# Two-layer decoder, one core: all keys and values of the cross-attention made at the front, six groups' of them parked in HBM

## The chip, the core and the metric

The kernel runs on one core of one Trainium2 chip. The metric is the device time of a whole execution in microseconds (us). The core has TensorE (PE, with its weight loads as PEld), VectorE (DVE), ScalarE (ACT), GpSimd (POOL) and SyncE (SP, which issues the DMAs); each runs its own instructions strictly in order and waits for others at semaphores. Matmul results lie in eight banks.

## The reference

The input x has 16 sequences of 128 rows of 256 numbers, and a context of the same shape. Six blocks follow each other, each with a layer norm behind its residual. In the order of the computation:

```python
x = _layernorm(x + _L0_attn_ref(x, ...))             # causal attention, one head
x = _layernorm(x + _L0_xattn_ref(x, k, bias, ctx, ctx, 8))   # long convolution of x times context
x = _layernorm(x + _L0_ffn_ref(x, ...))              # ternary weights, quantised rows
x = _layernorm(x + _L1_attn_ref(x, ...))             # recurrence with decay, group norm
x = _layernorm(x + _L1_xattn_ref(x, ctx, mask, ...)) # attention, 16 query heads, 4 key heads of 128
x = _layernorm(x + _L1_ffn_ref(x, ...))              # gated, fp8
```

The change concerns the fifth. It sees the rows of two sequences against the context of the same two:

```python
k = (encoder_hidden_states @ Wk + bk).reshape(b, se, NKV, HD).transpose(0, 2, 1, 3)
v = (encoder_hidden_states @ Wv + bv).reshape(b, se, NKV, HD).transpose(0, 2, 1, 3)
k = _rmsnorm(k, kn_w)
scores = jnp.einsum('bhsd,bhed->bhse', q, k) * scale
```

Keys and values depend on the context and the weights alone, not on x.

## The kernel before

The 16 sequences are worked on in eight groups of two (GB = 2, GROUPS = 8). Each group passes through stations, and several groups are alive at once in different stations: station a (`front`: the causal attention and the convolution, on banks A0 and A1; later `ffn`, the last block), station c (`ternary_ffn` and `recurrent`, on C0 and C1; for group 0 the recurrence is a program of its own, r, on E0 and EY), station q (`queries` and `keys` of the cross-attention, on the bank EQ), x and y (`scores` of the group's first and second sequence, on E0 and E1) and o (`output`, on EY). Each program is a Python generator that yields between steps; `together` merges them into one instruction stream for each engine, in the order that the strings ORDER["pe"], ORDER["dve"] and so on give, one letter a step. The strings are written out; nothing is decided while it runs.

A group's keys and values (`keys`) are made so. SP loads the group's context, transposed, into `ccolE` (L375). TensorE makes four products of two matmuls each (L1240): the keys of the two sequences, then their values, all through the one bank EQ, so each waits until the one before has been read. VectorE adds the keys' bias `bk` from the bank into KX (L958). GpSimd squares KX into QS (L472), VectorE sums the squares by head (L961), GpSimd takes the inverse root and scales KX (L477). TensorE transposes KX, four pieces to a sequence (L1270), and ScalarE copies the result, with the norm's weights, into KTX (L634) and the values into VX (L642). KTX and VX have two buffers each, taken by the group's parity.

`station_q` sets when: groups 0 and 1 have their keys made before any queries, and the keys of group g + 1 are made between the queries of group g, n = 1 and n = 2 (`keys_made_with`). So two groups' keys are made at the front and six in the midst of the work. The queries of group 0 wait for the keys of group 1, and for the recurrence of group 0.

While few groups are alive, `keep_clock` (L1055) gives TensorE matmuls without use, 24, 30, 24 and 60 of them in the first group.

## Time and profile before

| what | value |
| --- | --- |
| median of 3 runs | 877.9 us (875.35 to 879.66) |
| profiled execution, its own time | 880.54 us |
| its span, first to last instruction | 877.6 us |
| mean granted TensorE clock | 0.98 |
| TensorE busy | 818.2 us (93%) |
| VectorE busy | 673.0 us (77%) |
| ScalarE busy | 522.4 us (60%) |
| GpSimd busy | 334.2 us (38%) |
| HBM read, written | 25.64 MB, 2.10 MB |

Busy time is the time in which an engine has an instruction in work. Matmuls overlap: one begins before the one ahead has ended, so the mean duration of a matmul is longer than the step from one to the next; a float32 matmul leaves two records. The granted clock is the share of full speed that the throttle gave TensorE in a stretch: 1.00 is 2.4 GHz, 0.50 is 1.2 GHz. "Idle before" is the time that an engine stood still ahead of an instruction, with what ended it.

### The profile page before, as it was taken

What the parts mean: (1) busy time and instruction counts of PE and PEld (TensorE: products, weight loads), DVE (VectorE), ACT (ScalarE), POOL (GpSimd) and SP (SyncE); (2) the same over time, 40 slices, a digit from 0 to 9 for tenths busy, and PEclk for the clock granted to TensorE, in tenths of its full rate; (3) what the DMA queues carried; (4) which work ended last, traced back from release to release, by engine and by line L of the source; (5) the groups of instructions that cost most, each with busy time, mean ns of one, the idle gap of its engine ahead of it and who ended that gap; (6) DMA issues with size and microseconds to landing.
All of it is one profiled execution on the core that took longest, in us unless ns stands there. A gap on an engine that the chain in (4) does not pass through costs nothing.

```text
span 877.6 us, 14510 instructions
## 1 busy us (share of the span) xinstructions
PE 818.2 (93%) x5004; PEld 639.2 (73%) x5004; DVE 673.0 (77%) x1592; ACT 522.4 (60%) x1299; POOL 334.2 (38%) x419
## 2 busy tenths in 40 slices
PE   6877978999999999999999999999999999999984
PEld 5654856888786778777787777866788767787763
DVE  2696786888898869886897879986897789546554
ACT  4546126546636776387644975279634779568763
POOL 1453724533554336421762244713373244212100
PEclk9898989999999999999999999999999999999998
DMA  8942010010001000100001000010000000000000
GB/s 289 372 128 96 13 37 13 1 25 13 1 1 25 25 13 2 25 13 13 13 5 33 1 13 13 2 36 1 13 1 13 1 1 1 13 1 1 13 1 24
DMA packets 37064, 28.66 MB, mean 33 GB/s; under 512 B 18688, under 2 KB 34560, under 8 KB 36608
## 3 DMA queue, kind: packets, MB, share of 16 engines
q1 hardware_dynamic: 36992, 27.74, 10.3%
q8 instruction: 40, 0.66, 0.3%
q14 instruction: 32, 0.26, 0.1%
HBM read 25.64 MB, written 2.10 MB: 32 GB/s over the span
## 4 chain that ended last, share of the span: by engine, by line
PE 66%; DVE 19%; ACT 7%; issue 3%; POOL 3%; DMA 1%; POOLq 0%; DVEq 0%; SPq 0%; ACTq 0%
PE bank L1322 9%; PE bank L1361 9%; PE bank L1049 5%; PE bank L1340 5%; PE bank L1350 5%; PE bank L1240 5%; PE bank L1120 2%; PE bank L1345 2%; PE bank L1118 2%; PE bank L1121 2%; PE bank L1150 2%; PE bank L1188 2%; PE bank L1043 2%; DVE S L977 1%; PE bank L1068 1%
## 5 line engine op out<-in xcount | busy, mean ns | idle before, releaser
L1322 PE MATMUL bank<-XTE,w_xq 128*128 128x256 f32 x512 | 122.0, 381 | 0.8 <-ACT QA L670 0.8
L678 ACT ACTIVATE S<-S,mx 128x128 f32<-128x128 f32 x256 | 99.4, 395 | 37.9 <-DVE mx L980 37.4
L1361 PE MATMUL bank<-w_xo,OX 128*128 128x256 f32 x512 | 116.0, 380 | 0.0
L1322 PEld LDWEIGHTS bank<-XTE,w_xq 128*128 128x128 f32 x512 | 94.6, 191 | 17.4 <-issue 5.0
L1361 PEld LDWEIGHTS bank<-w_xo,OX 128*128 128x128 f32 x512 | 95.9, 190 | 15.5 <-issue 2.8
L669 ACT ACTIVATE QS<-bank,per_partition_sb 128x256 f32<-128x256 f32 x128 | 60.6, 473 | 53.1 <-PE bank L1322 47.4
L977 DVE SCALAR_TENSOR_TENSOR S<-bank,rq,xmask 128x128 f32<-128x128 f32 x256 | 71.5, 342 | 17.1 <-PE bank L1340 12.5
L1340 PEld LDWEIGHTS bank<-KTX,QA 128*128 128x128 f32 x512 | 63.8, 192 | 9.8 <-issue 7.5
L1340 PE MATMUL bank<-KTX,QA 128*128 128x128 f32 x512 | 67.9, 277 | 0.2 <-ACT OX L690 0.2
L289 POOL TENSOR_TENSOR prod<-XTA,ccolA 128x256 f32<-128x256 f32 x96 | 59.6, 652 | 22.1 <-PE bank L1121 15.8
L1350 PE MATMUL bank<-PT,VX 128*128 128x512 f32 x128 | 67.2, 610 | 0.2 <-ACT PT L685 0.2
L690 ACT ACTIVATE OX<-bank,bv_sb 128x512 f32<-128x512 f32 x64 | 44.0, 689 | 38.4 <-PE bank L1350 29.6
L452 POOL TENSOR_TENSOR H<-H,g 128x1024 f32<-128x1024 f32 x16 | 37.8, 2362 | 65.9 <-ACT Q L603 65.9
L1240 PE MATMUL bank<-w_xkv_sb,ccolE 128*128 128x512 f32 x128 | 60.7, 596 | 1.7 <-DVE KX L958 0.7
L670 ACT ACTIVATE QA<-bank,per_partition_sb 128x256 f32<-128x256 f32 x128 | 60.9, 476 | 0.0
L397 POOL TENSOR_SCALAR vq<-SSQ 128x8 f32<-128x8 f32 x32 | 8.8, 274 | 131.6 <-DVE SSQ L968 130.7
L398 POOL TENSOR_TENSOR rq<-vq,minus_half 128x8 f32<-128x8 f32 x32 | 54.5, 1703 | 2.7
L685 ACT ACTIVATE PT<-bank 128x512 f32<-128x512 f32 x64 | 38.2, 603 | 23.8 <-PE bank L1345 23.8
L984 DVE TENSOR_TENSOR S<-S,rs 128x512 f32<-128x512 f32 x64 | 48.9, 764 | 2.2
L795 DVE TENSOR_TENSOR Zc<-bank,ccolA 128x512 f32<-128x512 f32 x64 | 43.6, 681 | 8.9 <-PE bank L1118 4.5
L1120 PE MATMUL bank<-prod,taps_sb 128*128 128x128 f32 x256 | 49.9, 277 | 0.3 <-DVE Zc L795 0.2
L1121 PE MATMUL bank<-prod,taps_sb 128*128 128x128 f32 x256 | 49.5, 275 | 0.0
(223 smaller groups left out, 1878.0 us busy)
## 6 DMA issues: line engine op xcount, KB each, us to landing
xin<-in_x SPq DMA_DIRECT2D x8, 256.0 KB, 2.7
taps_sb<-in_taps SPq DMA_DIRECT2D x1, 2048.0 KB, 11.7
cnat<-in_ctx SPq DMA_DIRECT2D x8, 256.0 KB, 2.7
ccolA<-in_ctxT SPq DMA_DIRECT2D x32, 64.0 KB, 2.7
ccolE<-in_ctxT SPq DMA_DIRECT2D x16, 128.0 KB, 2.5
w_xq<-in_L_xattn_Wq SPq DMA_DIRECT2D x1, 2048.0 KB, 12.1
w_xo<-in_L_xattn_Wo SPq DMA_DIRECT2D x1, 2048.0 KB, 17.7
out_x<-X SPq DMA_DIRECT2D x8, 256.0 KB, 2.1
```

Of the source, the lines that this page charges most:

```text
L289: ins = eng.tensor_tensor(prod[:, hq % 2, k, b].rearrange("p (h j i) -> p h j i", i=CONV_CH, j=CONV_CH), v.unsqueeze(2).broadcast_to([P, 4 ...
L669: nc.scalar.activation(QS[:, h], q, ACT.Square, bias=bq[:, hh:hh + 1])
L670: ins = nc.scalar.activation(QA[:, n % 2, h], q, ACT.Identity, bias=bq[:, hh:hh + 1])
L678: ins = nc.scalar.activation(S[:, b, seq(h)], S[:, b, seq(h)], ACT.Exp, bias=mx[:, b, h:h + 1], accum_out=sm[:, b, h:h + 1])
L977: ins = nc.vector.scalar_tensor_tensor(s3[:, h], EB[b][:, seq(h)], rq[:, n % 2, b * XGROUP + h:b * XGROUP + h + 1], xmask[:], ALU.mult, AL ...
L1120: nc.tensor.matmul(out[:, :, h], taps[:, hq * 4 + h, 0:P], mv_[:, 1], start=True, stop=False)
L1121: ins = nc.tensor.matmul(out[:, :, h], taps[:, hq * 4 + h, P:], mv_[:, 0], start=False, stop=True)
L1240: ins = nc.tensor.matmul(EQ[:], ccolE[:, k, b], w_xkv[:, k, v], start=k == 0, stop=k == HALVES - 1)
L1322: ins = nc.tensor.matmul(cols(EQ)[:, h], w_xq[:, k, hh * XDIM:(hh + 1) * XDIM], XTE[:, k], start=k == 0, stop=k == HALVES - 1)
L1340: ins = nc.tensor.matmul(EB[b][:, seq(h)], QA[:, n % 2, h, seq(b)], KTX[g % 2][:, b, n], start=True, stop=True)
L1350: sig(nc.tensor.matmul(EB[b][:], VX[g % 2][:, b, n * XDIM:(n + 1) * XDIM], PT[:, b], start=True, stop=True), f"e_o{b}")
L1361: ins = nc.tensor.matmul(rows(EY)[:, b], OX[:, h, b], w_xo[:, n * XGROUP + h], start=n == 0 and h == 0 and b == 0, stop=n == XKV - 1 and h ...
```

## The change

All keys and values are made at the front, by a program k of their own, in the order of groups 2 to 7 and then 0 and 1 (MADE). They use two banks in turn, EQ for a group's first sequence and E1 for its second, so that a product of one sequence need not wait for the other's copy. The intermediate keys have two buffers (KX, and QS, which the queries use later), and so have the contexts (`ccolE`, and XTE, also of the queries). On each engine the products of a group stand ahead of the transposes of the group before.

The first six of them (groups 2 to 7) are stored to HBM, 512 KB of keys and 512 KB of values each (`spill`), since KTX and VX still have two buffers; SP loads each back (`reload`) once the scores and outputs of the group two earlier have been taken. ScalarE's copy of the values into a buffer waits until the store of the group before in that buffer has landed (`kv_out`). Groups 0 and 1 stay. The squares and their sums go from GpSimd (one multiplication) and VectorE (one reduction) to VectorE alone: eight scalar_tensor_tensor instructions with an accumulated sum, one to a head and sequence, whose products go to UE and are not used. VectorE's addition of the keys' bias from the bank stays what it was. The decay's transposes move from E1 to E0, some semaphores are merged, and all five order strings are new. The matmuls without use stay.

The diff, cut to its core (the first lines are constants and buffers; then the order of the keys; then SP, GpSimd, ScalarE, VectorE and TensorE in turn; last SP's order string; in `keys_made` and `keys_turned` of TensorE only the new text stands):

```diff
+MADE = (2, 3, 4, 5, 6, 7, 0, 1)
+KEPT = 2
...
-        vk, rk = sb("vk", [GB * XKV]), sb("rk", [GB * XKV])
+        vk, rk = sb("vk", [2, GB * XKV]), sb("rk", [2, GB * XKV])
...
+        KXs = KX[:], QS[:].rearrange("p (b h) s -> p b (h s)", b=GB)
+        CTX = ccolE[:], XTE[:].rearrange("p k (b s) -> p k b s", b=GB)
+        squares = UE[:].bitcast(BF).rearrange("p b (n e) -> p (b n) e", e=XDIM)
+        KB = EQ, E1
+        spilled = tuple(nc.dram_tensor(f"{n}_spilled", (len(MADE) - KEPT, P, GB * BANK), F, kind="Internal").ap() for n in ("keys", "values"))
...
-        def keys_made_with(g):
-
-            return g + 1 if 1 <= g < GROUPS - 1 else None
-
-        def station_q(keys, queries):
-            for g in range(2):
-                yield from keys(g, 0)
-                yield from keys(g, 1)
+        def made_at(g):
+
+            return MADE.index(g)
+
+        def spilled_at(m):
+
+            return 32 * (m + 1)
+
+        def keys_here(eng, g, name, b):
+
+            if g < KEPT:
+                eng.wait_ge(sems[name], nth(made_at(g), GB, b))
+            else:
+                eng.wait_ge(sems[f"kv_in{g % 2}"], 32 * (g // 2))
+
+        def station_k(made, turned):
+            for m, g in enumerate(MADE):
+                yield from made(m, g)
+                if m:
+                    yield from turned(m - 1, MADE[m - 1])
+            yield from turned(len(MADE) - 1, MADE[-1])
+
+        def no_turning(m, g):
+            return ()
+
+        def station_q(queries):
             for g in range(GROUPS):
-                made = keys_made_with(g)
                 for n in range(XKV):
                     yield from queries(g, n)
-                    if made and n in (1, 2):
-                        yield from keys(made, n - 1)
 
...
-            def keys(g):
-                yield
-                if g > 0:
-                    sp.wait_ge(sems["e_kv"], nth(g - 1, 2 * GB, 2 * GB - 1))
+            def context(m):
+                yield
+                if m >= 2:
+                    sp.wait_ge(sems["e_kv"], nth(m - 2, 2 * GB, 2 * GB - 1))
                 for k in range(HALVES):
-                    src = group(a["ctxT"], g)[:, k * P:(k + 1) * P, :]
-                    sp.dma_start(ccolE[:, k], src.rearrange("b p s -> p b s")).then_inc(sems["ctx_e"], 16)
+                    src = group(a["ctxT"], MADE[m])[:, k * P:(k + 1) * P, :]
+                    sp.dma_start(CTX[m % 2][:, k], src.rearrange("b p s -> p b s")).then_inc(sems[f"ctx_e{m % 2}"], 16)
+
+            def buffers(g):
+                return KTX[g % 2][:].rearrange("p b n t -> p (b n t)"), VX[g % 2][:].rearrange("p b n -> p (b n)")
+
+            def spill(m):
+                yield
+                sp.wait_ge(sems["e_vc"], nth(m, GB, 1))
+                sp.wait_ge(sems["e_kTc"], nth(m, GB, 1))
+                for dst, src in zip(spilled, buffers(MADE[m])):
+                    sp.dma_start(dst[m], src).then_inc(sems["kv_out"], 16)
+
+            def reload(g):
+                yield
+                for b in range(GB):
+                    sp.wait_ge(sems[f"e_sc{b}"], nth(g - 2, XKV, XKV - 1))
+                    sp.wait_ge(sems[f"e_o{b}"], nth(g - 2, XKV, XKV - 1))
+                sp.wait_ge(sems["kv_out"], spilled_at(len(MADE) - KEPT - 1))
+                for dst, src in zip(buffers(g), spilled):
+                    sp.dma_start(dst, src[made_at(g)]).then_inc(sems[f"kv_in{g % 2}"], 16)
+
+            def keys():
+                spills = len(MADE) - KEPT
+                for m in range(4):
+                    yield from context(m)
+                for m in range(spills):
+                    yield from spill(m)
+                    if m + 4 < len(MADE):
+                        yield from context(m + 4)
+
+            def reloads():
+                for g in range(KEPT, GROUPS):
+                    yield from reload(g)
 
...
-            together(ORDER["sp"], s=set_up(), a=each_group(front), q=each_group(keys), o=each_group(store))
+            together(ORDER["sp"], s=set_up(), a=each_group(front), k=keys(), v=reloads(), o=each_group(store))
...
-            def keys(g, half):
-                if half == 1:
-                    return
-                yield
-                gp.wait_ge(sems["e_kc"], nth(g, GB, 1))
-                sig(gp.tensor_tensor(KS, *(KX[:].rearrange("p b n -> p (b n)"),) * 2, ALU.mult), "e_ks")
-                yield
-                gp.wait_ge(sems["e_vk"], nth(g))
-                order(inverse_root(rk[:], vk[:], XDIM * 1e-6, vk[:]))
-                heads = KX[:].rearrange("p b (n e) -> p (b n) e", n=XKV)
-                sig(gp.tensor_tensor(heads, heads, rk[:].unsqueeze(2).broadcast_to([P, GB * XKV, XDIM]), ALU.mult), "e_kn")
+            def keys(m, g):
+                KX = KXs[m % 2]
+                yield
+                gp.wait_ge(sems["e_vk"], nth(m))
+                order(inverse_root(rk[:, m % 2], vk[:, m % 2], XDIM * 1e-6, vk[:, m % 2]))
+                heads = KX.rearrange("p b (n e) -> p (b n) e", n=XKV)
+                sig(gp.tensor_tensor(heads, heads, rk[:, m % 2].unsqueeze(2).broadcast_to([P, GB * XKV, XDIM]), ALU.mult), "e_kn")
 
...
+            def keys_made(m, g):
+                for b in range(GB):
+                    yield
+                    act.wait_ge(sems["e_kv"], nth(m, 2 * GB, GB + b))
+                    if m >= 2 and b == 0:
+                        act.wait_ge(sems["kv_out"], spilled_at(m - 2))
+                    sig(nc.scalar.activation(VX[g % 2][:, b], KB[b][:], ACT.Copy), "e_vc")
+
+            def keys_turned(m, g):
+                for b in range(GB):
+                    yield
+                    act.wait_ge(sems["e_kT"], nth(m, GB, b))
+                    if m == 0 and b == 0:
+                        act.wait_ge(sems["pool_const"], 3)
+                    sig(nc.scalar.activation(KTX[g % 2][:, b].rearrange("p n t -> p (n t)"), KB[b][:], ACT.Identity, scale=qkw[:, 0:1]), "e_kTc")
 
...
-                    if n == 0 and pr == 0 and g == 0:
-                        act.wait_ge(sems["e_vk"], nth(1))
-                    if n == 2 and pr == 0 and made:
-                        act.wait_ge(sems["e_vk"], nth(made))
...
-            def keys(g, half):
-                if half == 1:
-                    return
-                for b in range(GB):
-                    yield
-                    dve.wait_ge(sems["e_kv"], nth(g, 2 * GB, b))
-                    sig(nc.vector.tensor_tensor(KX[:, b], EQ[:], bk[:], ALU.add), "e_kc")
-                yield
-                dve.wait_ge(sems["e_ks"], nth(g))
-                sig(nc.vector.tensor_reduce(vk[:], KS.rearrange("p (m e) -> p m e", e=XDIM), AX, ALU.add), "e_vk")
+            def keys(m, g):
+                for b in range(GB):
+                    yield
+                    dve.wait_ge(sems["e_kv"], nth(m, 2 * GB, b))
+                    if m >= 2:
+                        dve.wait_ge(sems["e_kT"], nth(m - 2, GB, 1))
+                    sig(nc.vector.tensor_tensor(KXs[m % 2][:, b], KB[b][:], bk[:], ALU.add), "e_kc")
+                yield
+                dve.wait_ge(sems["e_kc"], nth(m, GB, 1))
+                if m > 0:
+                    dve.wait_ge(sems["e_vk"], nth(m - 1))
+                heads = KXs[m % 2].rearrange("p b (n e) -> p (b n) e", n=XKV)
+                for i in range(GB * XKV):
+                    ins = nc.vector.scalar_tensor_tensor(squares[:, i], heads[:, i], 1.0, heads[:, i], ALU.mult, ALU.mult,
+                                                         accum_out=vk[:, m % 2, i:i + 1])
+                sig(ins, "e_vk")
 
...
+                    if g == 0 and j == 1:
+                        pe.wait_ge(sems["dscaleT_ready"], 1)
...
+            def keys_made(m, g):
+                for v in range(2):
                     for b in range(GB):
                         yield
+                        if m == 0:
+                            pe.wait_ge(sems["loaded_f"], 16 * for_group["f"])
+                        pe.wait_ge(sems[f"ctx_e{m % 2}"], 32 * (m // 2 + 1))
+                        if v == 1:
+                            pe.wait_ge(sems["e_kc"], nth(m, GB, b))
+                        elif m == 0:
+                            pe.wait_ge(sems["w_turned_k"], 1)
+                            pe.wait_ge(sems["w_qk_in"], 1)
+                            pe.wait_ge(sems["w_vo_in"], 1)
+                        elif m == 1:
+                            pe.wait_ge(sems["e_vc"], nth(0, GB, b))
                         else:
+                            pe.wait_ge(sems["e_kTc"], nth(m - 2, GB, b))
+                        for k in range(HALVES):
+                            ins = nc.tensor.matmul(KB[b][:], CTX[m % 2][:, k, b], w_xkv[:, k, v], start=k == 0, stop=k == HALVES - 1)
+                        sig(ins, "e_kv")
+
+            def keys_turned(m, g):
+                for b in range(GB):
+                    yield
+                    if m < len(MADE) - 1:
+                        pe.wait_ge(sems["e_vc"], nth(m + 1, GB, b))
+                    else:
+                        pe.wait_ge(sems["e_kTc"], nth(m - 1, GB, b))
+                    if b == 0:
+                        pe.wait_ge(sems["e_kn"], nth(m))
+                    for i in range(XKV):
+                        ins = nc.tensor.transpose(KB[b][:, seq(i)], KXs[m % 2][:, b, i * XDIM:(i + 1) * XDIM], ident[:])
+                    sig(ins, "e_kT")
 
...
-                        pe.wait_ge(sems["e_kTc"], nth(1, GB, 1))
+                        pe.wait_ge(sems["e_kTc"], nth(len(MADE) - 1, GB, 1))
...
-                    pe.wait_ge(sems["e_kTc"], nth(g, GB, b))
+                    keys_here(pe, g, "e_kTc", b)
...
-                    pe.wait_ge(sems["e_vc"], nth(g, GB, b))
+                    keys_here(pe, g, "e_vc", b)
...
-        "asssasqssasaqssaaqaaaaqoaaqoaaqoaaqoqoooo"
+        "asssaskkssasksskakkkakkkkkkakaaavaoavaoavaoavaovvoooo"
```

What the new strings do on TensorE around the end of group 0's convolution (OT are its results, KX and QS the intermediate keys, ccolE and XTE the contexts, bank6 is EQ, bank5 is E1). Before:

```order
L1037 MATMUL bank5<-ident,dscale 128x128 x2
L1127 MATMUL bank0<-ident,OT 128x128 x4
L1055 MATMUL bank7<-ident_bf 128x128 x60
L1240 MATMUL bank6<-w_xkv_sb,ccolE 128x512 x4
L1270 MATMUL bank6<-ident,KX 128x128 x4
L1175 MATMUL bank2<-ident_bf,QQ 128x128 x8
L1270 MATMUL bank6<-ident,KX 128x128 x4
L1043 MATMUL bank0<-ident,Z 128x128 x4
```

Now:

```order
L1075 MATMUL bank4<-ident,dscale 128x128 x2
L1308 MATMUL bank6<-ident,KX 128x128 x4
L1165 MATMUL bank0<-ident,OT 128x128 x4
L1093 MATMUL bank7<-ident_bf 128x128 x60
L1308 MATMUL bank5<-ident,KX 128x128 x4
L1295 MATMUL bank6<-w_xkv_sb,ccolE 128x512 x2
L1295 MATMUL bank5<-w_xkv_sb,ccolE 128x512 x2
L1295 MATMUL bank6<-w_xkv_sb,ccolE 128x512 x2
L1295 MATMUL bank5<-w_xkv_sb,ccolE 128x512 x2
L1308 MATMUL bank6<-ident,QS 128x128 x4
L1081 MATMUL bank0<-ident,Z 128x128 x4
L1308 MATMUL bank5<-ident,QS 128x128 x4
```

By this place two groups' products (eight, of which two stood there before) have gone ahead of OT's transposes, and the third group's four follow right behind the first group's transposes.

VectorE at the end of the same convolution (Zc and OT are its steps; wscale, dinv and dscaleT belong to the set-up). Before:

```order
L958 TENSOR_TENSOR KX<-bank6,bk_sb 128x512
L795 TENSOR_TENSOR Zc<-bank1,ccolA 128x512
L723 TENSOR_TENSOR wscale<-ln_plus,ln_minus 128x3
L724 TENSOR_SCALAR wscale<-wscale 128x2
L725 TENSOR_SCALAR wscale<-wscale 128x1
L798 TENSOR_REDUCE OT<-Zc 128x2x32
L795 TENSOR_TENSOR Zc<-bank0,ccolA 128x512
L728 TENSOR_SCALAR dinv<-dscale 128x256
L729 RECIPROCAL dinv<-dinv 128x256
```

Now:

```order
L990 TENSOR_TENSOR KX<-bank5,bk_sb 128x512
L997 SCALAR_TENSOR_TENSOR UE,vk<-KX 128x128 x8
L827 TENSOR_TENSOR Zc<-bank1,ccolA 128x512
L830 TENSOR_REDUCE OT<-Zc 128x2x32
L827 TENSOR_TENSOR Zc<-bank0,ccolA 128x512
L755 TENSOR_TENSOR wscale<-ln_plus,ln_minus 128x3
L756 TENSOR_SCALAR wscale<-wscale 128x2
L757 TENSOR_SCALAR wscale<-wscale 128x1
L830 TENSOR_REDUCE OT<-Zc 128x2x32
L990 TENSOR_TENSOR QS<-bank6,bk_sb 128x512
L990 TENSOR_TENSOR QS<-bank5,bk_sb 128x512
L997 SCALAR_TENSOR_TENSOR UE,vk<-QS 128x128 x8
```

Ahead of the last reductions of group 0's convolution stand four additions of the bias, where one stood, and two sets of squares.

ScalarE behind it, with the semaphores that it waits for; only the new order is shown (VX are values, KTX finished keys, XTA the normalised input of group 1):

```order
L680 ACTIVATE VX0<-bank6 128x512 [waits kv_out,e_kv]
L680 ACTIVATE VX0<-bank5 128x512 [waits e_kv]
L688 ACTIVATE KTX1<-bank6,qkw 128x512 [waits e_kT]
L588 ACTIVATE XTA<-bank0,per_partition_sb 128x256 [waits a_zT,loaded_a]
L588 ACTIVATE XTA<-bank0,per_partition_sb 128x256
L592 ACTIVATE QT<-bank1 128x512 [waits a_qv]
```

The first of these is the third group made; behind its wait for the first group's store stand the second group's keys and group 1's attention.

## Rows read from the trace of the kernel before

**Rows 1.** The page: busy time by engine, and the chain that ended last.
```profile
PE 818.2 (93%) x5004; PEld 639.2 (73%) x5004; DVE 673.0 (77%) x1592; ACT 522.4 (60%) x1299; POOL 334.2 (38%) x419
...
PE 66%; DVE 19%; ACT 7%; issue 3%; POOL 3%; DMA 1%; POOLq 0%; DVEq 0%; SPq 0%; ACTq 0%
```

**Rows 2.** Stretches: length, busy PE, PEld, DVE, ACT, POOL, granted clock, DMA share, GB/s.
```profile
34.98:54.23 19.25, 16.02 (x113) 13.68 (x111) 16.99 (x31) 7.68 (x10) 6.83 (x9) 0.96 0.77 280
54.23:135.42 81.19, 64.92 (x392) 48.40 (x393) 61.17 (x144) 31.90 (x55) 38.55 (x49) 0.89 0.18 49
...
34.98:192.47 157.49, 133.03 (x836) 104.60 (x835) 124.43 (x280) 69.24 (x141) 72.36 (x91) 0.93 0.21 65
192.47:246.00 53.53, 53.27 (x319) 42.75 (x318) 44.98 (x105) 35.07 (x98) 25.72 (x33) 1.00 0.02 6
246.00:540.00 294.00, 291.43 (x1779) 228.03 (x1778) 245.17 (x599) 191.62 (x492) 119.72 (x145) 1.00 0.06 15
540.00:643.60 103.60, 99.21 (x606) 77.35 (x605) 87.96 (x198) 61.23 (x152) 44.22 (x55) 1.00 0.05 11
643.60:855.00 211.40, 207.68 (x1212) 159.66 (x1211) 147.27 (x355) 140.55 (x376) 62.47 (x73) 0.99 0.02 5
```

**Rows 3.** Timeline of PE: start, duration, instruction, idle before with its releaser.
```profile
54.23 0.66 PE L1127 MATMUL bank<-ident,OT 128*128 128x128 f32 x4 [2.53 <-DVE OT L798]
...
66.80 0.69 PE L1270 MATMUL bank<-ident,KX 128*128 128x128 f32 x4
67.28 1.06 PE L1043 MATMUL bank<-ident,Z 128*128 128x128 f32 x4
...
82.93 0.41 PE L1085 MATMUL bank<-ident,S 128*128 128x128 f32 x2 [3.90 <-ACT S L550]
...
123.29 3.78 PE L1049 MATMUL bank<-w_o_sb,NT 128*128 128x256 f32 x8 [3.80 <-DVE NT L942]
...
135.42 1.97 PE L1322 MATMUL bank<-XTE,w_xq 128*128 128x256 f32 x8
```

**Rows 4.** Stretches for the products (L1240) alone: length, busy PE, PEld, clock, DMA.
```profile
34.98:54.23 19.25, 3.87 (x8) 1.36 (x8) 0.96 0.77 280
54.23:135.42 81.19, 11.45 (x24) 4.17 (x24) 0.89 0.18 49
...
246.00:540.00 294.00, 24.62 (x52) 9.18 (x53) 1.00 0.06 15
```

**Rows 5.** Chain of waits from 250 us: start, duration, instruction.
```profile
253.46 1.72 PE bank L1240 x4
```

**Rows 6.** Groups by line: count, busy us, mean ns, idle before.
```profile
L958 DVE TENSOR_TENSOR KX<-bank,bk_sb 128x512 f32<-128x512 f32 x16 | 10.9, 680 | 1.3 <-PE bank L1240 1.1
L961 DVE TENSOR_REDUCE vk<-QS 128x8 f32<-128x1024 f32 x8 | 9.6, 1206 | 0.0
...
L678 ACT ACTIVATION_READ_ACCUMULATOR S<-S,mx 128x1 f32 x256 | 49.3, 193 | 0.0
...
L472 POOL TENSOR_TENSOR QS<-KX 128x1024 f32<-128x1024 f32 x8 | 15.1, 1893 | 20.5 <-DVE KX L958 20.5
```

**Rows 7.** Timeline of DVE: scalar_tensor_tensor on a bank, on SBUF alone, of 128 columns.
```profile
70.81 0.69 DVE L864 SCALAR_TENSOR_TENSOR SW<-SW,bank 128x512 f32<-128x512 f32 x1 [3.88 <-ACT SW L599]
...
112.46 0.68 DVE L913 SCALAR_TENSOR_TENSOR R<-R,dscaleT 128x512 f32<-128x512 f32 x1
...
166.12 1.12 DVE L977 SCALAR_TENSOR_TENSOR S<-bank,rq,xmask 128x128 f32<-128x128 f32 x4
```

**Rows 8.** DMA issues: count, KB each, median us from issue to landing.
```profile
w_xo<-in_L_xattn_Wo SPq DMA_DIRECT2D x1, 2048.0 KB, 17.7
out_x<-X SPq DMA_DIRECT2D x8, 256.0 KB, 2.1
...
stage<-in_up SPq DMA_DIRECT2D x2, 512.0 KB, 4.6
```

**Rows 9.** Timeline of SP's issues.
```profile
71.75 1.32 SPq L325 DMA_DIRECT2D stage<-in_lin  x2
```

More of the change, by code:

```diff
@@ L489, in output @@
                 yield from norm(g, "e", 0, 1)
-            together(ORDER["pool"], s=set_up(), a=station_a(front, ffn), c=station_c(ternary_ffn, recurrent), r=recurrent(0), q=station_q(keys, queries), o=each_group(output))
+            together(ORDER["pool"], s=set_up(), a=station_a(front, ffn), c=station_c(ternary_ffn, recurrent), r=recurrent(0), k=station_k(keys, no_turning), q=station_q(queries), o=each_group(output))
         @block.scalar
@@ L995, in output @@
                 norm_out("e", UE, x)
-            together(ORDER["dve"], s=set_up(), a=station_a(front, ffn), c=station_c(ternary_ffn, recurrent), r=recurrent(0), q=station_q(keys, queries),
+            together(ORDER["dve"], s=set_up(), a=station_a(front, ffn), c=station_c(ternary_ffn, recurrent), r=recurrent(0), k=station_k(keys, no_turning), q=station_q(queries),
                      x=each_group(lambda g: scores(g, 0)), y=each_group(lambda g: scores(g, 1)), o=each_group(output))
@@ L1235, in recurrent @@
                 project_rows(C1, lambda k, b: NT[:, b, k], lambda k: w_o1[:, k], "d_y")
-            def keys(g, half):
-                def product(v, b):
-                    for k in range(HALVES):
-                        ins = nc.tensor.matmul(EQ[:], ccolE[:, k, b], w_xkv[:, k, v], start=k == 0, stop=k == HALVES - 1)
-                    sig(ins, "e_kv")
-                def keys_made():
-                    yield
-                    pe.wait_ge(sems["loaded_f"], 16 * for_group["f"])
-                    pe.wait_ge(sems["ctx_e"], nth(g) * 32)
-                    if g == 0:
-                        pe.wait_ge(sems["w_turned_k"], 1)
-                    elif g == 1:
-                        pe.wait_ge(sems["e_kTc"], nth(0, GB, 1))
-                    else:
-                        pe.wait_ge(sems["e_vq"], nth(g - 1, XKV, 1))
-                    product(0, 0)
-                    yield
-                    pe.wait_ge(sems["e_kc"], nth(g, GB, 0))
-                    product(0, 1)
-                def keys_turned():
+            def keys_made(m, g):
+                for v in range(2):
@@ L1271, in keys_turned @@
-                        sig(ins, "e_kT")
-                def values():
-                    for b in range(GB):
-                        yield
-                        if b == 1:
-                            pe.wait_ge(sems["e_vc"], nth(g, GB, 0))
-                        elif g < 2:
-                            pe.wait_ge(sems["e_kc"], nth(g, GB, 1))
-                        else:
-                            pe.wait_ge(sems["e_kTc"], nth(g, GB, 1))
-                        product(1, b)
-                if half == 0:
-                    yield from keys_made()
-                    if g < 2:
-                        yield from values()
-                else:
-                    yield from keys_turned()
-                    if g >= 2:
-                        yield from values()
+                        if m == 0:
+                            pe.wait_ge(sems["loaded_f"], 16 * for_group["f"])
@@ L1367, in output @@
                         keep_clock(EQ, 56)
-            together(ORDER["pe"], s=set_up(), a=station_a(front, ffn), c=station_c(ternary_ffn, recurrent), r=recurrent(0), q=station_q(keys, queries),
+            together(ORDER["pe"], s=set_up(), a=station_a(front, ffn), c=station_c(ternary_ffn, recurrent), r=recurrent(0), k=station_k(keys_made, keys_turned), q=station_q(queries),
                      x=each_group(lambda g: scores(g, 0)), y=each_group(lambda g: scores(g, 1)), o=each_group(output))
```

118 lines of the change are left out of this document (40 added, 78 removed).

## The prediction

> **What bounds the kernel now.** I read the page's busy shares first: TensorE is busy 93% of the span, VectorE 77%, and TensorE carries 66% of the chain that ended last [rows 1]. Such a share is an average, so next I cut the span into stretches, at points where the program changes character [rows 2]. From 192.47 to 855 us TensorE is busy 651.6 of 662.5 us at a granted clock of 0.99 to 1.00: there only TensorE work that goes away can bring anything. From 34.98 to 192.47 us it is busy 133.0 of 157.5 us (0.84), and the granted clock is 0.93. Between 1.2 and 2.4 GHz a mean of 0.93 is 14% of the stretch, 22 us, at the lower level. So this front holds 24.5 us of idle TensorE and up to 11 us lost to the half clock. Before 34.98 us the first weights arrive, and after 855 us the last group drains; the change moves little of either. The timeline shows why the front has holes: few groups are alive, and TensorE waits for one chain at a time, 2.53 us for VectorE's last reduction, 3.90 for ScalarE's exponentials, 3.80 for VectorE's normalised rows [rows 3]. Keys and values depend on the context alone, so they could stand in these holes. Now two groups' are made in the front, and six later, where TensorE has no room [rows 4].
>
> **The change part by part.**
> *TensorE, moved.* One product (two matmuls of 512 columns) advances the chain by 1.72 us, and four transposes take 0.48 us, from 66.80 to the next start at 67.28 [rows 3, 5]. A group has four products and two sets of transposes: 4 x 1.72 + 2 x 0.48 = 7.84 us. Six groups: 47.0 us leave the full part and enter the front. Nothing is added or removed on TensorE in sum.
>
> *TensorE, where it lands.* The front's 133.0 us, less up to 11 us of half clock, plus 47.0, is 169 us of work at full clock. How long the front becomes depends on the share at which TensorE can then be kept busy. At the present 0.84 it lasts 201 us; at the 0.99 of the later stretches, 171 us; with no hole filled at all it would be 157.5 + 47.0 = 204.5. I take 0.92, about the middle, because the keys can fill a hole but the same long chains of groups 0 to 2 remain, and VectorE gets fuller (below): 169 / 0.92 = 183.7 us, which is **20.8 us** less than 204.5. Bounds: 3.5 and 33.5 us.
>
> *VectorE and GpSimd.* Before, GpSimd squared a group's keys (1.89 us) and VectorE summed them (1.21 us) [rows 6]. Now VectorE does eight scalar_tensor_tensor of 128 columns with a sum. This form with a sum is nowhere in the trace. Nearest is the same operation with a 128-column bank operand, four in 1.12 us, 0.28 each [rows 7]: 2.25 us a set. For an upper bound I add to each the 0.19 us that ScalarE's separate reading of a sum takes [rows 6]: 3.8 us. The keys' bias was already added by VectorE from the bank, 0.68 us [rows 6], and costs the same at its new place. In the front VectorE has 124.4 us of work [rows 2] and gets 12 more bias additions (8.2 us) and 8 x 2.25 - 2 x 1.21 = 15.6 us: 148 us of 183.7, or 0.81 against 0.79 now. I count nothing for it there: in the first convolution, where the order puts two sets of squares and three bias additions, 6.5 us, TensorE gets six products, 10.3 us, in the same place. GpSimd loses 1.89 us a group; it is busy 38% of the span [rows 1] and sets no end here, so I count 0.
>
> A rule speaks against the squares. The trace has scalar_tensor_tensor over 512 columns with two float32 operands from SBUF at 0.68 us, and with one from a bank at 0.69 us: no difference [rows 7]. The Trainium skill, "Vector Engine (DVE) Microarchitecture Reference", section 7, says that such an instruction with two non-bf16 SBUF sources has half the throughput, as no port is left for the accumulator. The squares are exactly this, with a sum. By the rule a set would take about 4.5 us (an estimate), two of them in the first convolution would make VectorE last there, and the total below would be 871 instead of 867. The row without a sum does not bear it out, so I go by the row.
>
> *The full part.* From 246 to 540 us VectorE is busy 245.2 of 294 us (0.83), and TensorE idles 2.6 us [rows 2]. The stretch loses 52 of the 128 product records [rows 4], 3.25 groups: TensorE 25.5 us, VectorE 3.25 x 2.57 = 8.4 us (two bias additions and one sum a group). That leaves 236.8 us of VectorE in 265.9 us: 0.89. In the stretch from 540 to 643.6 us, with VectorE at 0.85, TensorE already idles 4.2% [rows 2]; so I take 4% of 265.9 us, 10.6 us, against 2.6 now: **8 us given back**. Bounds: 0 (the order still hides it) and 16 (7%). After 643.6 us VectorE's share is 0.70 and stays about that; I count nothing.
>
> *The parked groups.* Six groups of 1 MB leave for HBM in the front and come back later. SP issues 12 stores and 12 loads more, of which each takes it well under 1 us (a pair 1.32 us [rows 9]); the loads are issued when the group two ahead is done with its buffer, about one group (80 to 100 us) before they are wanted, so they cost 0, and the DMA share there is 0.02 to 0.06 [rows 2]. The stores are different. ScalarE's copy of a group's values (L642 before) now waits until the group two earlier has landed in HBM, and in its queue behind that copy stand the next transposed keys and the next group's normalised input. One such loop runs from a group's last transposed keys through its stores to the second next group's values, the next group's transposes and its keys. No store of this size is in the trace: stores of 256 KB land in 2.1 us, and a pair of 512 KB loads in 4.6 us at a quiet time [rows 8]. I take 5 us, as the pair is the nearest in size. Between the transposes and the first values that need the buffer TensorE has three products, 5.2 us; so the wait is nearly covered, and I count **2 us**. Bounds: 0 and 25 (rival C). SP itself holds other loads behind these waits (x for group 2 behind the second pair of stores), but the order puts each behind work that ends before the load was due.
>
> *Sum,* against the profiled execution's own 880.5 us (its span of 877.6 and 2.9 around it): 880.5 - 20.8 + 8 + 2 = 869.7. That execution stands 2.6 us above the median of the three runs, 877.9, so I predict **867 us** as a median.
>
> **The rivals.**
> *A, the front fills almost fully.* The keys are loose work with no deadline but the first scores, and an order that spreads them well reaches 0.97, with only 3 us given back later: 169 / 0.97 = 174 us, 30.3 us less; 880.5 - 30.3 + 3 - 2.6 = 851 us. For it: TensorE is held at 0.98 to 0.99 wherever several stations are alive [rows 2]. Against: VectorE would stand at 148 of 174, 0.85, where TensorE idled 4.2%.
>
> *B, the change does not do what it says: the end stays.* On in-order engines every key product in front of a step of group 0's or 1's chain delays that chain, so the front ends up at 0.87, 194 us, 10 us less, and the fuller VectorE takes 10 us back later: 878 us. For it: VectorE is at 0.88 of the first convolution already (16.99 of 19.25 us, from 34.98 to 54.23) [rows 2].
>
> *C, the stores set the pace: slower.* The loop above has 3 us of its own (two copies, transposes, a scaled copy) besides the landing. It starts at some 69 us (a group's last transposes at 66.80 us [rows 3], and their copy) and runs seven times before the first queries. These start now at 135.42 us [rows 3], 57 us before the front's end; by the sum above that end is at 34.98 + 183.7 = 218.7, so they come at about 161 us. So it decides from a period of (161 - 69) / 7 = 13 us, a landing of about 10 us. The 2 MB load that met a full queue took 17.7 us [rows 8]; if the stores land in 13 us, the period is 16 us and the first queries come 22 us later: 889 us. For it: the stores share SP's queue and the DMAs with the last weight loads, issued at 71.75 us [rows 9]. Against: from 54 to 135 us the DMA share is only 0.18 [rows 2], and the stores' 6 MB and the added contexts do not fill the rest.
>
> **How the numbers follow.** A measurement of this kernel can tell about 0.5%, 4.4 us, from no change. Chances: the forecast, 858 to 873 us, 0.45; A, 0.17; B and whatever else ends within 4.4 us of 877.9, 0.20; C and other slower ends, 0.18. So faster 0.62, same 0.20, slower 0.18. The range reaches from A's time to just short of C's, 851 to 886 us: some 0.08 is left out below and 0.10 above. The squares' rule (871 us) lies inside the forecast's case; I give it 0.1 of it.
>
> **What would show it.** Right: TensorE's busy share in the stretch up to the first group's output near 0.92 with a granted clock of 0.97 or more; all product records before about 160 us; the stretch from group 0's last output to group 3's at about 275 us instead of 294; each set of squares 2.2 to 3.8 us; ScalarE's value copies waiting at most 2 us for a store. Wrong: the values waiting for DMA repeatedly and TensorE's idle time in the front following them (C); the front shorter by over 28 us (A); TensorE's idle time after group 0 above 25 us, released by VectorE (B).

## The result and the profile after

The changed kernel takes 873.3 us (median of 9 runs, 869.2 to 874.9) beside 876.5 us for the kernel before (9 runs, 872.9 to 879.9): a ratio of 0.995, with a 95% interval of 0.993 to 0.997. It is faster by about 3.3 us, 0.4%, where 10.9 were forecast. The profiled execution took 874.0 us, with a span of 872.2: 5.4 us less than the span of before. In its own time it is 6.6 us ahead of the profiled execution of before (880.5), which stood 4.0 us above the median of its nine runs, while this one stands 0.7 above its own. So the two profiles lie some 3 us further apart than the medians.

The page's busy shares hardly moved ([rows 1] before):

```profile
PE 822.1 (94%) x5004; PEld 637.3 (73%) x5004; DVE 660.7 (76%) x1712; ACT 519.3 (60%) x1299; POOL 314.4 (36%) x411
...
PE 67%; DVE 15%; ACT 9%; issue 3%; SPq 3%; POOL 2%; DMA 1%; DVEq 0%; POOLq 0%; ACTq 0%
```

So the stretches again, cut at the events of [rows 2] (without the one at 246 us): the first matmul of the convolution (taps), the end of group 0's first output matmuls, then the last outputs of groups 3, 4 and 7. Columns: length, busy PE, PEld, DVE, ACT, POOL, granted clock, DMA share, GB/s.

```profile
0.00:41.67 41.67, 25.46 (x158) 21.73 (x159) 12.28 (x34) 17.52 (x30) 8.17 (x20) 0.84 0.97 332
41.67:224.59 182.92, 173.62 (x978) 125.45 (x978) 146.23 (x422) 83.33 (x167) 92.46 (x109) 0.98 0.26 83
224.59:555.40 330.81, 324.65 (x2023) 258.08 (x2023) 276.09 (x689) 217.81 (x574) 124.40 (x164) 1.00 0.08 24
555.40:650.00 94.60, 92.28 (x576) 72.66 (x575) 77.78 (x193) 58.36 (x150) 32.80 (x45) 1.00 0.07 21
650.00:848.10 198.10, 193.66 (x1171) 151.69 (x1170) 137.77 (x353) 134.91 (x369) 54.70 (x70) 1.00 0.03 9
```

Against the same stretches of before: up to the first taps 41.67 us instead of 34.98, **6.7 us lost**. From there to the first output 182.9 us; before it was 157.7 (34.98 to 192.7), and 47.0 us of work came in, so **21.8 us gained**. From the first output to the end of the span 647.6 us instead of 684.9; 47.0 us of work left and 37.3 came off, so **9.7 us given back**. Together 6.7 - 21.8 + 9.7 = -5.4 us, the difference of the spans. The two terms that the forecast rested on came out near their size. What it lacks stands ahead of the first tap, where it had said that little moves. TensorE's timeline there (start, duration, instruction, idle time before with its releaser), first of the changed kernel, then of the kernel before:

```profile
22.82 0.41 PE L1123 MATMUL bank<-ident,S 128*128 128x128 f32 x2 [1.38 <-ACT S L599]
27.17 0.99 PE L1070 MATMUL bank<-abs_sum,ones 128*128 128x1 f32 x4 [3.93 <-ACT w_gv L561]
28.02 2.05 PE L1128 MATMUL bank<-V,PT 128*128 128x256 f32 x4
...
35.02 0.66 PE L1081 MATMUL bank<-ident,X 128*128 128x128 f32 x4 [2.23 <-DVE X L779]
36.45 2.04 PE L1138 MATMUL bank<-SK,skip_w 128*128 128x512 f32 x2 [0.78 <-POOL SK L480]
...
40.85 0.96 PE L1070 MATMUL bank<-abs_sum,ones 128*128 128x1 f32 x4
41.67 2.05 PE L1156 MATMUL bank<-prod,taps_sb 128*128 128x128 f32 x8
43.52 0.63 PE L1158 MATMUL bank<-prod,taps_sb 128*128 128x128 f32 x2
```

```profile
23.77 1.13 PE L1090 MATMUL bank<-V,PT 128*128 128x256 f32 x4 [0.47 <-ACT PT L554]
...
27.27 0.58 PE L1032 MATMUL bank<-abs_sum,ones 128*128 128x1 f32 x4 [0.69 <-ACT w_gv L512]
29.15 0.69 PE L1043 MATMUL bank<-ident,X 128*128 128x128 f32 x4 [1.30 <-DVE X L747]
...
34.98 1.82 PE L1118 MATMUL bank<-prod,taps_sb 128*128 128x128 f32 x8
36.64 0.39 PE L1120 MATMUL bank<-prod,taps_sb 128*128 128x128 f32 x2
```

The new order tables put the matmul on the second weight's absolute sums (L1070) ahead of the attention's last matmul (L1128); before, it stood behind. ScalarE's row shows why that costs: the absolute values wait for the weight to arrive, and the copy of the probabilities, ready long before, stands behind them.

```profile
24.84 1.06 ACT L561 ACTIVATE w_gv<-stage 128x1024 fp8e4<-128x1024 f32 x1 [2.16 <-DMA stage<-in_w2T]
...
26.93 0.36 ACT L603 ACTIVATE PT<-bank 128x256 f32<-128x256 f32 x1
...
33.68 1.06 ACT L561 ACTIVATE w_dn<-stage 128x1024 fp8e4<-128x1024 f32 x1 [1.42 <-DMA stage<-in_w3T]
...
35.72 0.60 ACT L606 ACTIVATE XTA<-bank 128x512 f32<-128x512 f32 x1 [0.89 <-PE bank L1081]
```

Before, the copy of the probabilities ran 3.6 us sooner:

```profile
23.34 0.38 ACT L554 ACTIVATE PT<-bank 128x256 f32<-128x256 f32 x1 [0.59 <-PE bank L1085]
```

VectorE's first step behind the attention (UA) starts at 30.11 us instead of 25.02, so 5.1 of the 6.7 us are there with the second weight's sums. Its normalised rows (X) start at 34.23 instead of 28.36, and the first taps stand behind the third weight's sums as well (L1070 at 40.85).

In the front itself TensorE is busy 173.6 of 182.9 us. Its one long wait there (the next is 1.3 us) comes from the first parked group: SyncE issues that group's stores behind the loads of group 1's context, ScalarE's copy of the third set's values waits for them to land, and TensorE for the copy. The timeline of all engines, cut to the copy that ends a set of keys (KTX), SP's issues, and those who wait:

```profile
73.34 0.69 ACT L688 ACTIVATE KTX<-bank,qkw 128x512 f32<-128x512 f32 x1 [1.74 <-PE bank L1308]
...
74.51 3.35 SPq L336 DMA_DIRECT2D ccolA<-in_ctxT  x4
77.98 0.89 SPq L406 DMA_DIRECT2D keys_spilled<-KTX  x1
...
83.02 1.09 ACT L680 ACTIVATE VX<-bank 128x512 f32<-128x512 f32 x2 [3.68 <-DMA values_spilled<-VX]
...
83.67 0.69 PE L1308 MATMUL bank<-ident,QS 128*128 128x128 f32 x2 [3.50 <-ACT VX L680]
```

The theory to test: the late first taps cost all of their 6.7 us at the end (S). The rivals: the stretches behind take the delay up (V); the stores (C) or VectorE's squares hold the front.

### The profile page after: what moved, and what is told of

It reads as the page before. It is cut to its first block, busy times and chain, and to the rows that moved or that the text cites. A ratio compares the mean times of both kernels' runs of the same rounds, so it can differ in the third digit from the quotient of the medians.

```text
span 872.2 us, 14686 instructions
## 1 busy us (share of the span) xinstructions
PE 822.1 (94%) x5004; PEld 637.3 (73%) x5004; DVE 660.7 (76%) x1712; ACT 519.3 (60%) x1299; POOL 314.4 (36%) x411
## 4 chain that ended last, share of the span: by engine, by line
PE 67%; DVE 15%; ACT 9%; issue 3%; SPq 3%; POOL 2%; DMA 1%; DVEq 0%; POOLq 0%; ACTq 0%
PE bank L1335 10%; PE bank L1374 9%; PE bank L1087 5%; PE bank L1353 5%; PE bank L1363 5%; PE bank L1295 4%; PE bank L1158 3%; PE bank L1156 3%; PE bank L1159 3%; PE bank L1188 2%; PE bank L1358 2%; PE bank L1228 2%; PE bank L1081 2%; PE bank L1341 2%; SPq L336 1%
## 5 line engine op out<-in xcount | busy, mean ns | idle before, releaser
L1353 PEld LDWEIGHTS bank<-KTX,QA 128*128 128x128 f32 x512 | 63.3, 191 | 12.9 <-issue 10.9
L710 ACT ACTIVATION_READ_ACCUMULATOR S<-S,mx 128x1 f32 x256 | 49.8, 195 | 0.0
L1018 DVE TENSOR_REDUCE mx<-S 128x4 f32<-128x512 f32 x64 | 43.9, 686 | 2.2
```

What stands on the lines that cost most here:

```text
L710: ins = nc.scalar.activation(S[:, b, seq(h)], S[:, b, seq(h)], ACT.Exp, bias=mx[:, b, h:h + 1], accum_out=sm[:, b, h:h + 1])
L1353: ins = nc.tensor.matmul(EB[b][:, seq(h)], QA[:, n % 2, h, seq(b)], KTX[g % 2][:, b, n], start=True, stop=True)
```

## The experiments

**Set-up order as before.** In the changed kernel's tables, the first letters:

```diff
 "pe":  -"asssasaasaaasaakaaak
        +"sassasaaasaaaakasaak
 "dve": -"aasssassasassaaaasaaaksasaaa
        +"aasssassaaasaassaaaaksasasaa
 "act": -"asssaasasassasss
        +"sassaasaasasssss
```

> The changed kernel, but with the set-up steps of its order tables where the kernel before has them: on ScalarE group 0's probabilities (PT) and normalised input (XTA) are copied ahead of the absolute sums of the second and third weight, on TensorE the attention's last matmul and the first taps stand ahead of the matmuls on those sums, on VectorE the normalised rows ahead of the second weight's rounding. Theory S (set-up): the first tap starts at 35 us instead of 41.7, and as TensorE is busy all the way from there, the end moves by the same: 6 to 7 us less than the changed kernel, about 867. Rival V (absorbed): the stretches behind are paced by VectorE and by the groups' own chains, so the first tap comes earlier but the first group's output and the end move by less than 2 us: 871 to 873. Rival D (weights too late): the keys' weights land at 37 us, so the first key products wait for them, and at most 4 us are gained: about 870.

Measured: 865.5 us (865.0 to 866.0), ratio to before 0.986 (0.984 to 0.989), 7.7 us less than the changed kernel, a little more than the 6 to 7 expected. The taps start at 33.5 us, 8.2 sooner, and the first output ends at 215.7 instead of 224.6. From there to the end of the span it is 647.5 us, against 647.6. TensorE's rows:

```profile
22.29 1.13 PE L1128 MATMUL bank<-V,PT 128*128 128x256 f32 x4 [0.47 <-ACT PT L603]
...
26.92 0.80 PE L1070 MATMUL bank<-abs_sum,ones 128*128 128x1 f32 x4 [1.83 <-ACT w_gv L561]
27.66 1.12 PE L1081 MATMUL bank<-ident,X 128*128 128x128 f32 x4
...
33.49 1.33 PE L1156 MATMUL bank<-prod,taps_sb 128*128 128x128 f32 x8
34.66 0.39 PE L1158 MATMUL bank<-prod,taps_sb 128*128 128x128 f32 x2
...
36.97 1.98 PE L1295 MATMUL bank<-w_xkv_sb,ccolE 128*128 128x512 f32 x4 [0.35 <-DMA w_xkv_sb<-in_w_xkv]
```

Theory S holds and V falls; the first product waits 0.35 us for its weights, so D falls too. The edit moves all of these steps at once; what each of them costs is not shown by a run.

**The reverse: the kernel before with the late set-up order.** The same letters exchanged the other way, nothing else.

> The kernel before with the changed kernel's order of the set-up steps on ScalarE, TensorE and VectorE, and nothing else of the change. Theory S: the first tap starts at 41 to 42 us instead of 35, and the kernel is 6 to 7 us slower than before: about 883. Rival V (absorbed): the front of the kernel before has 24 us of idle TensorE, which take up the delay: less than 2 us slower, about 877.

Measured: 883.0 us (881.7 to 886.4) beside 877.3 for before, ratio 1.007 (1.004 to 1.009): 5.7 us slower, just under the forecast. The taps start at 41.63 us. The set-up order alone, without keys or stores, makes the loss.

**The first stores ahead of group 1's context.** One exchange in SyncE's string of the changed kernel (here a is the load of group 1's context, k the first stores):

```diff
-"asssaskkssasksskakkkakkk
+"asssaskkssasksskkakkakkk
```

> The changed kernel, but SyncE issues the first parked group's two stores ahead of the loads of group 1's context instead of behind them. Theory S with a store term: the stores leave at about 74 instead of 78 us, ScalarE's copy of the third set's values comes about 4 us sooner, TensorE's wait of 3.5 us at 80 us goes, and the end moves by 2 to 4 us: about 870. Rival V: the wait goes but the end moves by less than 1 us. Rival C (DMA): the stores leave sooner but land later among the loads, and the wait stays above 2 us.

Measured: 869.0 us (866.8 to 870.5), ratio 0.990 (0.987 to 0.993), 4.3 us less than the changed kernel. The stores leave at 74.95 us and TensorE's wait goes from 3.50 to 0.57:

```profile
74.95 0.34 SPq L406 DMA_DIRECT2D keys_spilled<-KTX  x1
...
81.58 0.65 PE L1308 MATMUL bank<-ident,QS 128*128 128x128 f32 x4 [0.57 <-ACT VX L680]
```

The wait is 2.9 us shorter, and the granted clock from 80 to 100 us is 1.00 where it was 0.91. The set-up is still late here, so this is a second loss beside it; V falls again. With the set-up put back, the same exchange brings 2.3 us at most (865.5 above; 863.3 with both, below), so the two losses don't simply add up.

**All three edits.** Set-up as before, stores first, and the 60 matmuls without use behind group 0's convolution left out:

```diff
                 sig(ins, "b_oT")
-                if g == 0:
-                    keep_clock(EY, 60)
```

> The changed kernel with the set-up steps as before, the first stores ahead of group 1's context, and without the 60 small matmuls that keep TensorE's clock up behind group 0's first convolution (3.5 us; they compute nothing that is used). Theory S: 6 to 7 us from the set-up, 2 to 4 from the stores and up to 3.5 from the small matmuls where key products take their place: 860 to 864. Rival V: 869 to 873. Rival K (clock): without the 60 matmuls the granted clock falls in the slices behind 60 us, and the result is no better than the set-up's change alone, about 867.

Measured: 862.9 us (862.3 to 863.6), ratio 0.983 (0.981 to 0.986): the forecast of S. The granted clock from 60 to 80 us is 0.91, just as with the set-up alone put back, and the time is well below K's 867, so K falls. TensorE still waits 2.4 us for the values.

**The same with the 60 matmuls kept.**

> The kernel with all three edits, but with the 60 small matmuls behind group 0's first convolution kept. If they only fill the time in which the first store lands, then the wait for ScalarE's copy of the values is near 0 here instead of 2.4 us and the time is within 1.5 us of the kernel without them: 863 to 864.5. If they cost their full 3.5 us: 866 or more.

Measured: 863.3 us (860.9 to 864.5), ratio 0.985 (0.983 to 0.987), the same within the spread. TensorE's wait for the values is 0.4 us instead of 2.4, and the granted clock from 60 to 80 us is 1.00. So the matmuls cover the time in which the first store lands, and cost nothing that shows.

**Stores and loads of an eighth of the bytes.** On the kernel with all three edits; the columns left out keep what an earlier group left there:

```diff
-sp.dma_start(dst[m], src).then_inc
+sp.dma_start(dst[m][:, 0:P], src[:, 0:P]).then_inc
```

(and the load back likewise)

> The kernel with all three edits, with only the first 128 of each partition's 1024 columns of a parked tile stored and loaded back (an eighth of the bytes; the rest of the columns keep what an earlier group left, so the parked groups' attention is not the reference's). Theory S: the stores cost only the one wait of 2.4 us that TensorE still has for the third set's values: 859.5 to 861.5. Rival C (stores and loads set a pace, or their traffic slows other transfers): over 4 us less, below 859. If the wait is hidden elsewhere: no change, 862 to 863.5.

Measured: 860.7 us (859.8 to 860.9), ratio 0.981 (0.979 to 0.984), 2.2 us less: the one wait that was left, which goes from 2.4 to 0.7 us. Rival C falls: neither the stores nor the loads set a pace.

**Half of VectorE's maximum.**

```diff
-tensor_reduce(mx[:, b], s3, AX
+tensor_reduce(mx[:, b], s3[:, :, 0:P // 2], AX
```

> The kernel with all three edits, with the running maximum of the second attention's scores taken over the first 64 of each head's 128 columns (the other half is left out of the maximum). That frees about 0.27 us of VectorE 64 times (a reduction of 256 columns takes 0.42 us, of 512 columns 0.69), 17 us in all, nearly all of it behind the first group's output. If VectorE's load is what gives the 8 us back there: 3 to 8 us less, 855 to 860. Rival: TensorE's remaining waits there are ScalarE's and short, and the order keeps VectorE ahead: within 1 us, 862 to 864.

Measured: 862.6 us (861.5 to 862.9), ratio 0.984 (0.981 to 0.986), no change. Here is the stretch from the first output to group 7's last, with all three edits, and then with half the maximum:

```profile
213.20:836.90 623.70, 610.77 (x3768) 482.55 (x3767) 491.78 (x1232) 411.26 (x1094) 212.03 (x278) 1.00 0.06 19
```

```profile
213.20:836.20 623.00, 609.86 (x3766) 484.06 (x3767) 477.86 (x1232) 411.36 (x1091) 213.56 (x278) 1.00 0.06 19
```

VectorE has 13.9 us less to do (fourth figure), the stretch is 0.7 us shorter. VectorE's load isn't what is given back there.

**Every set of squares twice**, on the kernel with all three edits:

```diff
+                order(ins)
+                for i in range(GB * XKV):
+                    ins = nc.vector.scalar_tensor_tensor(squares[:, i], heads[:, i], 1.0, heads[:, i], ALU.mult, ALU.mult,
+                                                         accum_out=vk[:, m % 2, i:i + 1])
```

> The kernel with all three edits, with every set of squares done twice (eight more instructions a set, 1.8 us of VectorE, 14 us in all before the first queries). If the squares are hidden behind TensorE's products, as counted: at most 1.5 us more, 863 to 864.5. Rival (VectorE paces the front): 5 us more or worse, 868 or above.

Measured: 875.6 us (872.9 to 877.3), ratio 0.998 (0.996 to 1.000), 12.7 us more. This was the surprise: VectorE's busy time grew by 17.0 us (680.0 beside 663.0), and 12.7 us arrive at the end. They are lost in the front, where the first output ends at 225.1 us instead of 213.4. With it TensorE's clock fell, which is a part of the loss: from 100 to 140 us TensorE is busy 34.9 us at a granted clock of 0.91, with all three edits alone 38.2 at 1.00 (that line stands with the short squares below).

```profile
100.00:140.00 40.00, 34.93 (x191) 24.35 (x189) 37.33 (x118) 11.59 (x16) 20.91 (x25) 0.91 0.20 73
```

Two further runs asked what that means.

**Useless squares behind the signal:** as many instructions more on VectorE, but off the way from products to turned keys.

```diff
                 sig(ins, "e_vk")
+                dve.wait_ge(sems["e_vk"], nth(m))
+                for i in range(GB * XKV):
+                    ins = nc.vector.scalar_tensor_tensor(squares[:, i], bk[:, seq(i % XKV)], 1.0, bk[:, seq(i % XKV)], ALU.mult, ALU.mult)
+                order(ins)
```

> The kernel with all three edits, with eight useless squares (of the bias tile, without a sum) after each set, once the set's own end has been signalled: the same added VectorE time as in the kernel with double squares, but not between the keys' product and GpSimd's root. If double squares cost 12.7 us by VectorE's time alone: about the same here, 873 to 877. Rival (the longer way from the products to the turned keys): at most 4 us more, 863 to 867.

Measured: 877.2 us (875.6 to 880.2), ratio 1.001 (0.999 to 1.003), 14.3 us more than with all three edits, with 20.2 us more of VectorE (683.2 beside 663.0). So it is VectorE's time, not the longer way: the convolution's own steps come late behind it. TensorE's longest waits in this kernel's front (what waited, for what: us, times, longest):

```profile
PE bank L1169 <- DVE OT L830: 4.7, 1, 4.7
PE bank L1160 <- DVE Zc L827: 3.4, 1, 3.4
PE bank L1085 <- DVE X L779: 2.6, 1, 2.6
```

**Short squares:** 16 of 128 columns.

```diff
-scalar_tensor_tensor(squares[:, i], heads[:, i], 1.0, heads[:, i],
+scalar_tensor_tensor(squares[:, i, 0:16], heads[:, i, 0:16], 1.0, heads[:, i, 0:16],
```

> The kernel with all three edits, with every square and its sum taken over 16 of a head's 128 columns (the other 112 are left out of the sum of squares), which takes VectorE's sets from 1.8 to some 0.7 us: 8 to 9 us of VectorE less before the first queries. If the squares are hidden as they stand, and VectorE was only at the edge: at most 2 us less than the kernel with all three edits, 861 to 863. Rival (VectorE already sets part of the front): 4 us less or more, below 859.

Measured: 860.9 us (859.3 to 864.7), ratio 0.982 (0.979 to 0.985), 2.0 us less for 8.2 us less of VectorE (654.8 beside 663.0): at the edge of "hidden", and with a wide spread. Its profiled execution, the slowest of its runs, had the first product waiting 3.5 us for its weights and ended its first output at 215.4 us, behind the 213.4 with all three edits, so the trace does not show the gain. Taking over half of the squares' time away thus brings about 2 us at most, while adding as many squares again costs far more: behind the squares is no slack. With all three edits VectorE is busy 36.7 of the 40 us from 100 to 140 (fourth figure), TensorE 38.2:

```profile
100.00:140.00 40.00, 38.17 (x222) 27.66 (x221) 36.66 (x93) 14.14 (x24) 25.53 (x29) 1.00 0.25 80
```

## Why the prediction was wrong

The step that failed is the sentence "Before 34.98 us the first weights arrive, and after 855 us the last group drains; the change moves little of either." The change renews all five order tables, and the set-up shares these tables. The new ones move the second and third weight's absolute sums ahead of group 0's attention on ScalarE and TensorE, and a rounding ahead of its normalised rows on VectorE. That costs 6.7 us ahead of the first tap, on no term of the sum. Both directions show it: taken out of the change, 7.7 us come off; put into the kernel before, 5.7 us are added. Without it the change is worth 11.7 us against before (865.5 beside 877.3), close to the 10.9 forecast; that it comes so close is in part luck, as the full part below shows.

The whole difference adds up so, in spans: the forecast's terms are -20.8 + 2 + 8 = -10.8. The set-up adds 6.7, the front with its stores came out 3.0 better (-21.8, the stores' wait within it), and 1.7 more were given back: -5.4 measured.

By its own steps:

- **The front:** -20.8 forecast, -21.8 measured. The share of 0.92 was taken as the middle of its bounds, and it came out: 169 us of work in 182.9 us is 0.92. TensorE's busy share itself, the sign named, is 0.95 (173.6 of 182.9). The granted clock is 0.98 as asked for, and the holes of [rows 3] are filled. The last product starts at 163.3 us instead of before 160, the first queries at 176.5 instead of 161; yet the front's end, 224.6, is 5.9 behind the 218.7 of the sum, less than the set-up's loss.
- **Stores:** 2 us forecast. The landing is shorter than the 5 us assumed (medians of 2.9 for the keys, 3.8 for the values). The cost is one wait of 3.5 us, and it comes from the place in SyncE's queue: the keys were copied at 74.0 us, the store left at 78.0. The prediction looked at what the new entries hold up, and not at what they stand behind. Taking the wait away gave 4.3 us, and 2.3 at most with the set-up put back. This wait lies in the 182.9 us of the front, so it is not added again.
- **Squares:** 2.25 to 3.8 us a set forecast, 1.7 measured in seven of the eight: each square starts 0.21 us after the one ahead, and the reading of its sum, 0.08 us in a record of its own, lies inside that. By the Trainium skill, "Vector Engine (DVE) Microarchitecture Reference", section 7, the two SBUF sources that aren't bf16 would halve the throughput and make it about 4.5 us (an estimate); the trace doesn't bear that out here. The set at 107 us took 4.1 us, more than the upper bound: two of its squares took 1.54 and 1.35 us. Each of the two began while GpSimd had a large multiplication in work (2.35 us from 106.00, 1.36 us from 109.34) and ended 0.15 us after it; what couples them, no run tests.

```profile
64.09 0.28 DVE L997 SCALAR_TENSOR_TENSOR UE<-QS 128x128 bf16<-128x128 f32 x1
64.31 0.08 DVE L997 DVE_READ_ACCUMULATOR UE<-QS 128x1 f32 x1
64.31 0.28 DVE L997 SCALAR_TENSOR_TENSOR UE<-QS 128x128 bf16<-128x128 f32 x1
```

- **"I count nothing for it there"** (VectorE in the front) held by a hair: taking 8.2 us of VectorE away brought about 2 at most, and as many squares again cost over 12. VectorE's mean share, 0.80 (146.2 of 182.9 us), was the 0.81 forecast and didn't tell this; the 0.92 of the 40 us above does.
- **The full part:** 8 us given back forecast, 9.7 measured to the end of the span, but not for the reason given, so the size is luck. The stretch from group 0's last output to group 3's takes 278.0 us (277.4 to 555.4) where 275 was the sign, yet VectorE is busy 234.0 of it, 0.84 where 0.89 was forecast, and TensorE idles 5.3 us, not 10.6. From the first output's end to group 7's last, before (the changed kernel's is the last three rows above, taken together):

```profile
192.70:855.10 662.40, 651.47 (x3912) 507.68 (x3911) 525.23 (x1256) 428.24 (x1116) 252.13 (x304) 1.00 0.04 10
```

VectorE's share did not rise: 0.79 before (525.2 of 662.4) and 0.79 after (491.6 of 623.5); and 13.9 us off it bring 0.7. TensorE's idle time went from 10.9 us (662.4 less 651.5) to 12.9 (623.5 less 610.6); its busy time fell by 40.9 us, not 47.0; another 1.6 us are added behind group 7's last output. So most of what is given back is no wait at all. The price of 7.84 us a group, taken from single places [rows 3, 5], is not the cause: counted in the traces from each matmul's start to the next, without idle time, the six groups' products and transposes took 41.6 + 5.6 = 47.2 us in this stretch. But the 3764 matmul records that are in it both before and after took 604.0 us before and 610.3 after, at a granted clock of 1.00 in both. The prediction let the work that stays cost the same in the new order; it costs 6.3 us more. Why these matmuls follow each other more slowly there stays open.

## What to carry to other kernels

When a change renews an order table, compare the whole of it from its first entry, not only where the moved work is: a step that waits for a load must not stand ahead of one that is ready, and on a busy engine such a slip at the start is paid in full at the end. For new entries of a queue, look at what they wait behind as well as what waits behind them. An engine at 0.8 on average can be nearly full in the stretch that matters; adding work there as a test shows how far its cover reaches, where removing work shows little.

## What the chip showed that was not expected

- In the changed kernel TensorE idled 1.4, 3.9, 2.2 and 0.8 us between 22 and 37 us, and the convolution began at the lower clock level, 1.2 GHz: the granted clock from 41.67 to 46.00 us is 0.52, and a pair of its matmuls takes 0.63 us instead of 0.39. In the kernel before, and with the set-up put back, these pairs take 0.39 from the first on: there the clock fell too, to 0.50 from 30 to 36 us before and 0.51 from 30 to 34 us with the set-up put back, but it was up again ahead of the first pair. So the late start was paid a second time in clock, with about 2 us (4.3 us at 0.52).
- VectorE's busy time fell from 673.0 to 660.7 us, although the squares take more of it than the sums they replace. Instructions that the change did not touch got shorter: the scaling of H (16 of them) takes 1.10 us in the mean instead of 1.45. What shortened them, no run tests.
- From the first output's end to the end of the span, the five kernels with the changed tables there (as given, set-up back, stores first, all three, the 60 matmuls kept) take 646.6 to 647.7 us, whatever came ahead, and the kernel before takes 684.9 us as it is and 684.7 with the set-up late: here an order fixed on every engine passes a delay on undiminished.
